# One strip of output rows for each head in the probability-times-value product of an adaLN attention and mixture-of-experts block

## The chip, the cores and the metric

The kernel runs on 8 cores of one Trainium2 chip (trn2). Every core computes one eighth of the output, 128 of 1,024 tokens, and nothing passes between cores. The metric is the device time of an execution in microseconds (us), taken for the slowest core. Lower is better. Names of engines: PE is TensorE (its matrix products; PEld its weight loads), ACT is ScalarE, DVE is VectorE, POOL is GpSimd, SP is SyncE, which here only issues transfers.

## The reference

```python
mod = silu(c) @ wmod                                  # six rows of 256: sa, ca, ga, sb, cb, gb
h = layernorm(x) * (1 + ca) + sa                      # x is 1024 x 256
q, k, v = split(h @ Wqkv + bqkv)                      # 16 query heads of 16, 4 groups of keys and values
scores = einsum('bqhd,bkhd->bhqk', q, k) / 16
out = einsum('bhqk,bkhd->bqhd', softmax(scores), v)   # 4 heads share a group's keys and values
x = x + ga * (out @ Wout + bout)
h = layernorm(x) * (1 + cb) + sb                      # then 8 experts of width 256, the best 2 of a token kept
x = x + gb * experts(h)
```

All is float32. A core computes keys and values of all 1,024 tokens, queries of its own 128, and the experts for its own 128.

## The kernel before, in words

Each engine has its own program, written out by hand, and runs it in order; engines meet at semaphores. The part around the change is attention. Its work is cut into four units u, one for each group of four heads, and a unit into eight key tiles kt of 128 tokens.

1. **Scores** (`unit_scores`, L959). For one key tile, PE multiplies the tile's keys with the shifted queries of four heads: 128 output rows are keys, 512 columns are 4 heads times 128 queries. Three PSUM banks take turns. (Unit 0 is done in two parts of two heads, 256 columns each.)
2. **Exponentials** (`exponentials`, L475). ACT takes a score bank and writes exponentials into `probs`, a ring of three buffers. Each buffer holds four key tiles, called a quad; there are 8 quads in all, two to a unit.
3. **Values** (`values`, L973). When a quad's exponentials are there, PE multiplies them with the values `v_op`. This operand is 32 columns wide (16 values, a one whose product is the softmax denominator, and zeros), so a product fills 32 output rows. Key tile j of the quad (j = 0 to 3) writes rows 32j to 32j+31 of bank 6, a strip. Each strip so holds a partial sum over two of the unit's eight key tiles, for 4 heads in 512 columns. A quad is four products of 512 columns.
4. **Evacuation** (`attention_out`, L483). After both quads of a unit ACT copies bank 6, 128 rows by 512 columns, into `attn_raw`.
5. **Head sums** (`head_rows`, L981). For each of the four heads, PE multiplies the head's 128 columns of `attn_raw` (as the stationary operand) with `add_parts`, a 0/1 matrix of 17 columns, which adds the four strips and turns rows into queries. The result lies in bank 7.
6. **Normalisation** (`normalise_heads`, L678 and L680). DVE divides by the denominators. After two units `attention_rows` (L988) transposes their result, and after four `project_out` (L1001) multiplies with the output weights.

Bank 7 also serves other small products ("shift" rows L946, copied by ACT at L466). They take turns in the order of the list `MISC`, and PE waits for `misc_free` before each. In the same stretch PE runs the score products for the row maxima (`half_scores`, L927, two a head), which DVE reduces (L669); ACT, DVE and POOL split expert weights into a high and a low part (L489, L691, L368). POOL's last instruction (L326) is needed by the second layer norm.

The order of PE's work is the table `BETWEEN`: for each score step it lists what PE does behind the next step's scores, such as `("norm", 0)` for `head_rows(0)` or `("values", 2)`. The last unit's tail stands outside: `values(7)`, `project_out(0)`, `head_rows(3)`, 4 products that only keep PE busy (`keep_warm`, L832), `attention_rows(1)`, one more of those, and `project_out(1)`.

A float32 product appears in the trace as two passes over its columns, each with a weight load and a MATMUL record of its own (a pass is one record). A transpose is one pass.

Of the kernel before, what the change touches and what calls it, by code (L numbers as in the profile page):

```python
# [16 lines left out]
P = 128  # L17
T = 1024
D = 256
KT = T // P  # L20
C = D // P
BLK = 512
H, G, HD = 16, 4, 16
KV = G * HD
HPG = H // G
QKV = D + 2 * KV
EXPERTS, INNER = 8, 256
# [10 lines left out]
VW = 32  # L38
QUADS = KT // 4
PROB_BUFS = 3  # L40
# [29 lines left out]
WARM_UP = 30  # L70


SUMS = HD + 1
FIRST = C + P + EXPERTS + EXPERTS * EXPERTS + SUMS
ROWS = QKV + D + EXPERTS


def adaln_block(nc, first, x, wmod_a, wmod_b, wqkv, rows, wout, rwt, bgu, bdown, wgu, wdown, out):

    with ExitStack() as ctx:  # L80
        def sb(name, shape, dt=F32):
            return ctx.enter_context(nc.sbuf_tensor(name, shape, dt))
# [4 lines left out]

        first_sb = sb("first_sb", [P, FIRST])
        c_col = first_sb[:, 0:C]
        ident = first_sb[:, C:C + P]  # L90
        expert_rows = first_sb[:, C + P:C + P + EXPERTS]
        lower = first_sb[:, C + P + EXPERTS:FIRST - SUMS].rearrange("p (e j) -> p e j", e=EXPERTS)
        add_parts = first_sb[:, FIRST - SUMS:FIRST]
        x_sb = sb("x_sb", [P, KT, D])
        w_mod_b = sb("w_mod_b", [P, C, 4 * D])
        w_qkv = sb("w_qkv", [P, C, QKV])
# [24 lines left out]
        def w_down(e):  # L121
# [33 lines left out]
        v_op = sb("v_op", [P, KT, G, VW])  # L155
        neg_half = sb("neg_half", [P, H, HALVES])
        max_parts = sb("max_parts", [P, H, 2])
        probs = sb("probs", [P, PROB_BUFS, 4, BLK])
        attn_raw = sb("attn_raw", [P, 2, BLK])
# [19 lines left out]
        pick = sb("pick", [P, EXPERTS, P], F32R)  # L179
# [17 lines left out]
        ps = ctx.enter_context(nc.psum_tensor("ps", [P, 8, BLK], F32))  # L197
# [24 lines left out]
        max_full, max_done, max_joined, shift_hi, shift_lo, misc_full, misc_free, q_exp_ready = map(  # L222
            sem, ("max_full", "max_done", "max_joined", "shift_hi", "shift_lo", "misc_full", "misc_free", "q_exp_ready"))
        score_full, exp_done, pv_done, attn_evac, norm_step = map(
            sem, ("score_full", "exp_done", "pv_done", "attn_evac", "norm_step"))
# [16 lines left out]
        def misc_count(what):  # L242
            return MISC.index(what) + 1
# [5 lines left out]
        def score_step(u, kt, part):  # L249

            return KT * (u + (1 if u or part else 0)) + kt
# [149 lines left out]
        def _(act):  # L401
# [76 lines left out]
            def attention_out(u):  # L478
                act.wait_ge(pv_done, QUADS * (u + 1))
                if u >= 2:  # L480

                    act.wait_ge(misc_full, misc_count(("norm", u - 2)))
                nc.scalar.copy(attn_raw[:, u % 2, :], ps[:, 6, :]).then_inc(attn_evac, 1)  # L483

            def gu_high_part(i):

# [6 lines left out]
            for (u, part), unit in BETWEEN.items():  # L493
                for kt in range(KT):
                    exponentials(u, kt, part)
                    if (u, part, kt) == (0, 1, 1):
                        act.wait_ge(gates_full, 2 * C)
                        nc.scalar.copy(gates_raw[:, :, :], ps[:, 6, :].rearrange("p (b d) -> p b d", b=2)).then_inc(gates_evac, 1)
                    for i in HIGH_AT.get((u, part, kt), ()):
                        gu_high_part(i)  # L500
                    if u and kt == 3:
                        attention_out(u - 1)
                    for what, *which in unit[kt]:
                        if what == "shift":
                            shifted_queries(*which)

            attention_out(G - 1)

            act.wait_ge(proj_full, 1)
# [312 lines left out]
        def _(pe):  # L822
            def columns(col, w, at):

                for c in range(C):
                    last = nc.tensor.matmul(col, w[:, c, at:at + P], silu_rep[:, c, 0:1], start=(c == 0), stop=(c == C - 1))  # L826
                return last
# [11 lines left out]
            for i in range(2 * C):  # L839
                last = columns(ps[:, 7, i:i + 1], w_mod_a, i * P)  # L840
# [5 lines left out]
            def mod_b_column(bank, i):  # L846

                pe.wait_ge(mod_b_in, 16)
                return columns(ps[:, bank, i % C:i % C + 1], w_mod_b, D + i * P)
# [43 lines left out]
            for c in range(C):  # L893
                last = nc.tensor.matmul(ps[:, 6, 0:D], hT[:, c, 0:P], w_qkv[:, c, 0:D], start=(c == 0), stop=(c == C - 1))
# [14 lines left out]
            for c in range(C):  # L909
                last = mod_b_column(2, c)  # L910
# [23 lines left out]
            def misc_free_before(what):  # L934
                n = MISC.index(what)
                if n:
                    pe.wait_ge(misc_free, n)
# [24 lines left out]
            def values(quad):  # L962

                u, part = divmod(quad, QUADS)
                pe.wait_ge(exp_done, score_step(u, 4 * (part + 1), 1))
                if part == 0 and u:
                    pe.wait_ge(attn_evac, u)
                if quad == 0:

                    pe.wait_ge(v_ones, 2)  # L970
                    pe.wait_ge(gates_evac, 1)
                for j in range(4):
                    last = nc.tensor.matmul(ps[j * VW:(j + 1) * VW, 6, :], v_op[:, 4 * part + j, u, :],  # L973
                                            probs[:, quad % PROB_BUFS, j, :], start=(part == 0), stop=(part == QUADS - 1))
                last.then_inc(pv_done, 1)

            def head_rows(u):
                misc_free_before(("norm", u))
                pe.wait_ge(attn_evac, u + 1)
                for i in range(HPG):  # L980
                    last = nc.tensor.matmul(ps[:, 7, i * VW:i * VW + SUMS], attn_raw[:, u % 2, i * P:(i + 1) * P], add_parts,  # L981
                                            start=True, stop=True)
                last.then_inc(misc_full, 1)

            def attention_rows(c):
                misc_free_before(("attnT", c))
# [22 lines left out]
            def gate_chunk(b, c):  # L1009
# [24 lines left out]
            head_scores(3)  # L1034
            gate_chunk(0, 0)
            steps = {"head": head_scores, "values": values, "shift": shift_rows, "norm": head_rows, "attnT": attention_rows,
                     "gate": gate_chunk, "scale": mod_b_scales, "residual": residual}
            order = [(u, kt, part) for u, part in BETWEEN for kt in range(KT)]
            unit_scores(*order[0])
            for n, (u, kt, part) in enumerate(order):  # L1040
                if n + 1 < len(order):
                    unit_scores(*order[n + 1])
                for what, *which in BETWEEN[u, part][kt]:
                    steps[what](*which)
            values(QUADS * G - 1)
            pe.wait_ge(max_done, HALVES * H)
            project_out(0)
            head_rows(G - 1)
            keep_warm(2, 4)
            attention_rows(1)  # L1050
# [21 lines left out]
            for c in range(C):  # L1072
                last = nc.tensor.transpose(ps[:, (7, 2)[c], 0:P], x1n[:, c * P:(c + 1) * P], ident)
# [6 lines left out]
            for c in range(C):  # L1080
                last = nc.tensor.matmul(ps[:, 7, 2 * P:2 * P + EXPERTS], h2T[:, c, :], rw_t[:, c, :], start=(c == 0),
                                        stop=(c == C - 1))
# [112 lines left out]
```

## Time and profile before

| | |
|---|---|
| median of 3 runs | 95.80 us (95.67 to 96.03) |
| profiled execution, its own time | 95.71 us |
| span of the slowest core in it (core 3) | 93.9 us (8 cores: 92.5 to 93.9) |
| busy, core 3 | PE 86.4 us, DVE 58.5, ACT 48.0, POOL 42.8 |
| granted PE clock, mean of core 3 | 0.995 of full speed |
| values, L973 | 64 passes, 8.3 us busy |
| head sums, L981 | 32 passes |

The span runs from a core's first to its last instruction; 1.8 us of the execution's own time lie outside it. The rows below are of core 3. A MATMUL record lasts longer than the distance between two of them, since one starts while the last one's results still drain; so where the text counts PE time it uses the distance between starts. Times in windows and starts are counted from the span's begin.

### The profile page before, as it was taken

The page shows a single profiled execution, that of the slowest core. Times are in us where ns is not written, and L with a number is a line of the kernel's source. Part 1 is how long each engine was busy: PE and PEld are TensorE (multiplying, and loading weights), DVE is VectorE, ACT ScalarE, POOL GpSimd, SP SyncE. Part 2 cuts the span into 40 slices and gives each one's busy share as a digit, 9 for nine tenths or more (in the row PEclk, how much of TensorE's full clock was granted, in tenths as well). Part 3 has the DMA queues.
Part 4 walks back from the last instruction along what each step waited for, and adds up shares of the span by engine and source line. Part 5 has one row for each costly group of instructions (what it writes and reads, how often), then busy time and mean ns, then how long its engine had stood idle before and what let it go on. Part 6 is the DMA issues. An engine that isn't in the chain of part 4 may idle for free.

```text
span 93.9 us, 1639 instructions; the slowest of 8 cores (92.5 to 93.9 us)
## 1 busy us (share of the span) xinstructions
PE 86.4 (92%) x537; PEld 67.1 (71%) x537; DVE 58.5 (62%) x167; ACT 48.0 (51%) x108; POOL 42.8 (46%) x46
## 2 busy tenths in 40 slices
PE   5999499999989999999999999999999999999960
PEld 5999498979968986446745437267998787788840
DVE  0560787597898899799768370843485793347120
ACT  5000223584686899897559778420232634436310
POOL 7931321200099979999998898393200000000000
PEclk9999999999999999999999999999999999999997
DMA  2699998988999202992000000000000000000001
GB/s 52 116 80 232 372 204 255 383 331 328 349 311 293 105 3 59 415 311 108 0 7 0 0 0 0 0 3 7 0 0 0 0 0 0 0 3 0 0 0 56
DMA packets 2648, 10.29 MB, mean 110 GB/s; under 512 B 440, under 2 KB 704, under 8 KB 1744
## 3 DMA queue, kind: packets, MB, share of 16 engines
q1 hardware_dynamic: 2640, 10.19, 35.4%
q8 instruction: 4, 0.07, 0.3%
q14 instruction: 4, 0.03, 0.1%
HBM read 10.06 MB, written 0.13 MB: 109 GB/s over the span
## 4 chain that ended last, share of the span: by engine, by line
PE 69%; DMA 9%; ACT 9%; DVE 7%; issue 2%; SPq 1%; DVEq 0%
DMA w_mod_a<-in_wmod_a 9%; PE ps L973 8%; PE ps L959 8%; PE ps L1119 7%; PE ps L832 5%; PE ps L927 4%; PE ps L870 4%; PE ps L981 4%; PE ps L1096 4%; PE ps L1101 4%; PE ps L1097 4%; DVE neg_half L669 4%; ACT probs L475 4%; PE ps L826 3%; PE ps L1065 2%
## 5 line engine op out<-in xcount | busy, mean ns | idle before, releaser
L669 DVE TENSOR_REDUCE neg_half<-ps 128x1 f32<-128x512 f32 x32 | 20.4, 684 | 2.9 <-PE ps L927 2.7
L475 ACT ACTIVATE probs<-ps 128x512 f32<-128x512 f32 (+1 forms) x40 | 18.7, 526 | 4.5 <-PE ps L959 4.5
L832 PE MATMUL ps<-warm 128*128 128x128 f32 x108 | 15.6, 299 | 1.0 <-DVE warm L599 1.0
L832 PEld LDWEIGHTS ps<-warm 128*128 128x128 f32 x108 | 14.4, 211 | 1.1 <-DVE warm L599 1.0
L959 PE MATMUL ps<-queries,keys 128*128 128x512 f32 (+1 forms) x40 | 14.1, 411 | 0.4 <-ACT probs L475 0.4
L959 PEld LDWEIGHTS ps<-queries,keys 128*128 128x128 f32 x40 | 7.1, 188 | 7.6 <-ACT probs L475 4.2
L368 POOL TENSOR_TENSOR queries<-early,gu_high 128x512 fp32r<-128x512 f32 x8 | 10.8, 1374 | 2.7 <-DVE gu_high L691 2.7
L927 PE MATMUL ps<-keys,queries 128*128 128x512 f32 x32 | 11.5, 422 | 0.0
L326 POOL TENSOR_TENSOR rstd<-var_eps,minus_half 128x2 f32<-128x2 f32 (+1 forms) x5 | 3.7, 735 | 10.8 <-DVE var_eps L571 10.8
L973 PE MATMUL ps<-probs,v_op 128*32 128x512 f32 x64 | 8.3, 603 | 0.0
L411 ACT ACTIVATE early<-x_sb,minus_mean,rstd 128x256 f32<-128x256 f32 x4 | 2.4, 600 | 9.1 <-DVE minus_mean L588 9.1
L539 ACT COPY probs<-ps 128x256 f32<-128x256 f32 x8 | 3.0, 372 | 7.8 <-PE ps L1110 7.7
L792 DVE SCALAR_TENSOR_TENSOR probs<-probs,ps 128x256 f32<-128x256 f32 x8 | 3.3, 417 | 5.4 <-ACT probs L532 5.4
L1096 PE MATMUL ps<-gu_high,keys 128*128 128x512 f32 x16 | 6.4, 400 | 0.0
L927 PEld LDWEIGHTS ps<-keys,queries 128*128 128x128 f32 x32 | 5.8, 188 | 0.8 <-issue 0.2
L691 DVE CAST gu_high<-early 128x512 fp32r<-128x512 f32 x8 | 5.6, 747 | 0.0
L368 POOL TENSOR_TENSOR gu_low_own<-gu_first,gu_high 128x512 fp32r<-128x512 f32 x4 | 5.1, 1283 | 0.7 <-ACT gu_high L489 0.6
L981 PEld LDWEIGHTS ps<-first_sb,attn_raw 128*128 128x128 f32 x32 | 3.9, 191 | 1.6 <-ACT queries L466 0.9
L1101 PE MATMUL ps<-gu_high,keys 128*128 128x512 f32 x16 | 5.0, 394 | 0.0
L564 DVE BATCH_NORM_STATS2 stats<-x_sb 128x6 f32<-128x256 f32 x8 | 3.0, 416 | 3.2 <-DMA x_sb<-in_x 3.2
L336 POOL TENSOR_SCALAR b_gu_raw<-b_gu_raw 40x256 f32<-40x256 f32 x1 | 0.9, 854 | 8.8 <-PE ps L927 8.8
L527 ACT ACTIVATE probs<-ps 128x256 f32<-128x256 f32 x8 | 3.1, 388 | 3.0 <-PE ps L1101 3.0
(141 smaller groups left out, 168.2 us busy)
## 6 DMA issues: line engine op xcount, KB each, us to landing
early<-in_wgu SPq DMA_DIRECT2D x3, 1024.0 KB, 6.8
x_sb<-in_x SPq DMA_DIRECT2D x4, 256.0 KB, 8.3
w_mod_b<-in_wmod_b SPq DMA_DIRECT2D x1, 1024.0 KB, 10.4
gu_first<-in_wgu SPq DMA_DIRECT2D x1, 1024.0 KB, 12.6
w_mod_b<-in_wdown SPq DMA_DIRECT2D x1, 1024.0 KB, 6.4
gu_first<-in_wdown SPq DMA_DIRECT2D x1, 1024.0 KB, 7.8
w_mod_a<-in_wmod_a SPq DMA_DIRECT2D x1, 512.0 KB, 8.6
w_qkv<-in_wqkv SPq DMA_DIRECT2D x1, 384.0 KB, 8.6
```

The costliest lines, as they stand in the source:

```text
L368: nc.gpsimd.tensor_tensor(gu_low[e][:, c, :], w_gu[e // 2][:, e % 2, c, :], gu_high[:, e, c, :].bitcast(F32), ALU.subtract).then_inc(gu_lo, 1)
L475: nc.scalar.activation(probs[:, quad % PROB_BUFS, kt % 4, cols], ps[:, MAX_BANKS + n % SCORE_BANKS, cols], ACT.Exp, scale=1.0 / HD).then_i ...
L669: nc.vector.tensor_reduce(neg_half[:, n, half:half + 1], ps[:, at % MAX_BANKS, :], AXIS_X, ALU.max, negate=True).then_inc(max_done, 1)
L691: nc.vector.tensor_copy(gu_high[:, e, c, :], w_gu[e // 2][:, e % 2, c, :]).then_inc(gu_hi_dve, 1)
L832: nc.tensor.matmul(ps[:, bank, 0:P], warm[:, :], warm[:, :], start=True, stop=True)
L927: nc.tensor.matmul(ps[:, at % MAX_BANKS, :], q_max[:, g, i, :], k_op[:, g // 2, half * BLK:(half + 1) * BLK], start=True, stop=True).then_ ...
L959: nc.tensor.matmul(ps[:, MAX_BANKS + n % SCORE_BANKS, cols], k_op[:, u // 2, kt * P:(kt + 1) * P], q_exp[:, u, heads, :].rearrange("p i t ...
L973: last = nc.tensor.matmul(ps[j * VW:(j + 1) * VW, 6, :], v_op[:, 4 * part + j, u, :], probs[:, quad % PROB_BUFS, j, :], start=(part == 0), ...
L981: last = nc.tensor.matmul(ps[:, 7, i * VW:i * VW + SUMS], attn_raw[:, u % 2, i * P:(i + 1) * P], add_parts, start=True, stop=True)
L1096: nc.tensor.matmul(ps[:, bank, :], h2_high[:, c, :], gu_high[:, e, c, :], start=False, stop=False)
L1101: last = nc.tensor.matmul(ps[:, bank, :], h2_low[:, c, :], gu_high[:, e, c, :], start=False, stop=(c == C - 1))
L1119: last = nc.tensor.matmul(ps[:, 0, 0:D], actT[:, e % 2, c, :], w_down(e)[:, c, :], start=False, stop=(e == EXPERTS - 1 and c == IC - 1))
```

## The change

Values: the strip is now chosen by the head, not by the key tile. For key tile j of a quad PE runs four products of 128 columns, one for each head i, into rows 32i to 32i+31 and columns 0 to 127 of bank 6. All eight key tiles of a unit add into the same place. A quad is 16 products of 128 columns. When a unit is done, strip i holds the whole sum of head i.

The evacuation copies 128 columns. The head sums become one transpose of 128 x 128, which yields the same layout in bank 7 (head i at column 32i). `add_parts` goes, and with it 17 of 219 columns of the first transfer.

```diff
-                nc.scalar.copy(attn_raw[:, u % 2, :], ps[:, 6, :]).then_inc(attn_evac, 1)
+                nc.scalar.copy(attn_raw[:, u % 2, 0:P], ps[:, 6, 0:P]).then_inc(attn_evac, 1)
...
                 for j in range(4):
-                    last = nc.tensor.matmul(ps[j * VW:(j + 1) * VW, 6, :], v_op[:, 4 * part + j, u, :],
-                                            probs[:, quad % PROB_BUFS, j, :], start=(part == 0), stop=(part == QUADS - 1))
+                    kt = 4 * part + j
+                    for i in range(HPG):
+                        last = nc.tensor.matmul(ps[i * VW:(i + 1) * VW, 6, 0:P], v_op[:, kt, u, :],
+                                                probs[:, quad % PROB_BUFS, j, i * P:(i + 1) * P], start=(kt == 0),
+                                                stop=(kt == KT - 1))
                 last.then_inc(pv_done, 1)
...
-                for i in range(HPG):
-                    last = nc.tensor.matmul(ps[:, 7, i * VW:i * VW + SUMS], attn_raw[:, u % 2, i * P:(i + 1) * P], add_parts,
-                                            start=True, stop=True)
-                last.then_inc(misc_full, 1)
+                nc.tensor.transpose(ps[:, 7, 0:P], attn_raw[:, u % 2, 0:P], ident).then_inc(misc_full, 1)
...
-        "first": np.concatenate([c_col, np.eye(P, dtype=np.float32), pick, lower, add_parts], axis=1),
+        "first": np.concatenate([c_col, np.eye(P, dtype=np.float32), pick, lower], axis=1),
```

On PE, from the end of unit 2's head sums to the projection, these instructions stand in a row before (a product's name is its output and inputs, then the rows and columns of its output; x4 counts equal ones):

```order
L981 MATMUL ps<-first_sb,attn_raw 128x17 x4
L959 MATMUL ps<-queries,keys 128x512 x2
L988 MATMUL ps<-first_sb,attn 128x128
L973 MATMUL ps<-probs,v_op 32x512 x8
L1001 MATMUL ps<-w_out,attnT 128x256
L981 MATMUL ps<-first_sb,attn_raw 128x17 x4
L832 MATMUL ps<-warm 128x128 x4
L988 MATMUL ps<-first_sb,attn 128x128
```

And now, at the same place (lines have moved up by two in the file, but L973 and L981 keep their numbers):

```order
L981 MATMUL ps<-first_sb,attn_raw 128x128
L957 MATMUL ps<-queries,keys 128x512 x2
L986 MATMUL ps<-first_sb,attn 128x128
L973 MATMUL ps<-probs,v_op 32x128 x32
L999 MATMUL ps<-w_out,attnT 128x256
L981 MATMUL ps<-first_sb,attn_raw 128x128
L830 MATMUL ps<-warm 128x128 x4
L986 MATMUL ps<-first_sb,attn 128x128
```

Nothing changed its place; 8 products of 512 columns became 32 of 128, and each four head sums became one transpose. On ACT, around the copy of unit 1's result, before:

```order
L475 ACTIVATE probs<-ps 128x512 x7
L483 COPY attn_raw<-ps 128x512
L475 ACTIVATE probs<-ps 128x512
L466 CAST queries<-ps 128x512
L475 ACTIVATE probs<-ps 128x512 x7
```

And now:

```order
L473 ACTIVATE probs<-ps 128x512 x7
L481 COPY attn_raw<-ps 128x128
L473 ACTIVATE probs<-ps 128x512
L464 CAST queries<-ps 128x512
L473 ACTIVATE probs<-ps 128x512 x7
```

Only the copy's size differs.

## Rows read from the trace of the kernel before

**Rows 1.** Page, part 4: chain that ended last, by engine and line.

```profile
PE 69%; DMA 9%; ACT 9%; DVE 7%; issue 2%; SPq 1%; DVEq 0%
```

**Rows 2.** Chain in order of time, 44 to 59: start us, us, what.

```profile
43.95 0.60 ACT queries L466
...
44.59 1.06 PE ps L981 x8
...
46.67 0.99 PE ps L973 x8
...
52.06 1.06 PE ps L981 x8
...
57.84 0.80 PE ps L981 x8
```

**Rows 3.** ACT's timeline: start, us, what, [idle before, releaser].

```profile
46.02 1.09 ACT L475 ACTIVATE probs<-ps 128x512 f32<-128x512 f32 x2 [0.98 <-PE ps L959]
48.14 2.07 ACT L475 ACTIVATE probs<-ps 128x512 f32<-128x512 f32 x4 [1.04 <-PE ps L959]
...
54.59 2.07 ACT L475 ACTIVATE probs<-ps 128x512 f32<-128x512 f32 x4 [1.10 <-PE ps L959]
...
59.00 1.08 ACT L475 ACTIVATE probs<-ps 128x512 f32<-128x512 f32 x2 [0.53 <-PE ps L959]
```

**Rows 4.** PE's timeline, 59 to 64.5 us.

```profile
59.43 1.92 PE L973 MATMUL ps<-probs,v_op 128*32 128x512 f32 x16
61.28 0.70 PE L1001 MATMUL ps<-w_out,attnT 128*128 128x256 f32 x2
62.15 1.04 PE L981 MATMUL ps<-first_sb,attn_raw 128*128 128x17 f32 x8 [0.17 <-ACT attn_raw L483]
63.03 1.14 PE L832 MATMUL ps<-warm 128*128 128x128 f32 x8
64.01 0.27 PE L988 MATMUL ps<-first_sb,attn 128*128 128x128 f32 x1
```

**Rows 5.** Line L973, window 38.1 to 38.5: ns min/median/max, first and last start.

```profile
L973 PEld LDWEIGHTS ps<-probs,v_op x8: 106/108/109, 38.2 to 38.2; 128*32 128x32 f32 x8
L973 PE MATMUL ps<-probs,v_op x4: 617/617/617, 38.2 to 38.2; 128*32 128x512 f32 x4
```

**Rows 6.** Timelines of PEld and PE at the same step.

```profile
38.20 0.16 PEld L973 LDWEIGHTS ps<-probs,v_op 128*32 128x32 f32 x8 [0.24 <-issue]
38.20 1.06 PE L973 MATMUL ps<-probs,v_op 128*32 128x512 f32 x8
```

**Rows 7.** PE's timeline and line L946, a transpose of four heads.

```profile
43.32 0.60 PE L946 MATMUL ps<-first_sb,qx 128*128 128x128 f32 x4
L946 PEld LDWEIGHTS ps<-first_sb,qx x4: 138/139/141, 43.1 to 43.5; 128*128 128x128 f32 x4
L946 PE MATMUL ps<-first_sb,qx x4: 270/272/272, 43.3 to 43.6; 128*128 128x128 f32 x4
```

**Rows 8.** Copies out of PSUM by ACT: 512, 256 and 128 columns.

```profile
L483 ACT COPY attn_raw<-ps x4: 586/587/590, 42.4 to 61.4; 128x512 f32<-128x512 f32 x4
L539 ACT COPY probs<-ps x8: 372/372/373, 78.4 to 89.1; 128x256 f32<-128x256 f32 x8
L553 ACT COPY scoreT<-ps x1: 237/237/237, 75.9 to 75.9; 8x128 f32<-8x128 f32 x1
```

**Rows 9.** DVE's timeline in the tail.

```profile
63.22 0.18 DVE L678 RECIPROCAL rden<-ps 128x4 f32<-128x4 f32 x1 [1.28 <-PE ps L981]
63.44 0.22 DVE L680 TENSOR_TENSOR attn<-ps,rden 128x64 f32<-128x64 f32 x1
```

**Rows 10.** POOL's timeline in the tail.

```profile
60.24 1.42 POOL L368 TENSOR_TENSOR queries<-early,gu_high 128x512 fp32r<-128x512 f32 x1 [1.97 <-DVE gu_high L691]
61.62 2.67 POOL L368 TENSOR_TENSOR keys<-early,gu_high 128x512 fp32r<-128x512 f32 x2
66.32 0.57 POOL L326 TENSOR_TENSOR rstd<-var_eps,minus_half 128x1 f32<-128x1 f32 x1 [2.03 <-DVE var_eps L571]
```

More of the change, by code:

```diff
@@ L70 @@
 WARM_UP = 30
-SUMS = HD + 1
-FIRST = C + P + EXPERTS + EXPERTS * EXPERTS + SUMS
+FIRST = C + P + EXPERTS + EXPERTS * EXPERTS
 ROWS = QKV + D + EXPERTS
@@ L91, in adaln_block @@
         expert_rows = first_sb[:, C + P:C + P + EXPERTS]
-        lower = first_sb[:, C + P + EXPERTS:FIRST - SUMS].rearrange("p (e j) -> p e j", e=EXPERTS)
-        add_parts = first_sb[:, FIRST - SUMS:FIRST]
+        lower = first_sb[:, C + P + EXPERTS:FIRST].rearrange("p (e j) -> p e j", e=EXPERTS)
         x_sb = sb("x_sb", [P, KT, D])
@@ L1163 @@
     lower = np.tile(np.tri(EXPERTS, k=-1, dtype=np.float32).reshape(1, -1), (P, 1))
-    add_parts = np.tile(np.eye(VW, SUMS, dtype=np.float32), (P // VW, 1))
     c_col = np.asarray(L0_c).reshape(C, P).T
```

## The prediction, made before the changed kernel was run

> **What bounds the kernel now.** I read the chain of waits first. It gives PE 69% of the span and ACT 9% [rows 1], so what PE does not do saves time wherever the chain runs over it. The question is then whether the chain runs over the changed lines. In order of time it does: three of the four head sums (L981) of units 0 to 2 are pieces of it, 1.06, 1.06 and 0.80 us, and so is each values step (L973), about 1.0 us [rows 2]. The fourth head sum, 1.04 us, lies in the tail, where PE works one dependent step after another [rows 4]. Next I read ACT's own timeline, since ACT would be the next engine to bind: its exponentials stood idle 0.98, 1.04, 1.10 and 0.53 us for PE's scores [rows 3], so between 44 and 59 us it follows PE and is not full.
>
> **Values: same streaming, four times the passes.** The trace shows that the four strips work at once. In a values step all eight weight loads start within 0.05 us (0.16 us of loads less one record of 0.109 [rows 5, 6]), and four MATMUL records start with them, though each lasts 617 ns [rows 5]. The other four follow when those have streamed: the whole is 1.06 us, less one record of 0.617 is 0.44 us between two rounds [rows 5, 6]. Four rounds behind each other give (1.92 - 0.617)/3 = 0.434 [rows 4, 5]. So a pass of 512 columns takes 0.434 us, a column 0.85 ns, and a pass of 128 columns 0.108 us, if nothing but columns counts. A step had 2 rounds, 0.87 us; it gets 8 rounds of 128 columns (16 products, two passes each, four strips at once), 8 x 0.108 = 0.87 us. The columns balance exactly; what may be added is a cost for each round, of which there are 6 more in a step.
>
> What can a round cost more? Each round needs a new load in every strip. A load's record is 106 to 109 ns [rows 5], as long as the new pass, so it matters whether a record's length holds up the next pass. In the full array it does not: the four transposes of L946, 128 columns each, take (0.60 - 0.27)/3 = 0.11 us each, with load records of 139 ns [rows 7]. A strip's load record is shorter than that. Lower bound: 0.108 a round, nothing added. Upper bound: load and pass one behind the other, 0.109 + 0.108 = 0.217, which adds 0.87 us a step. I take the row of L946, whose passes are of the same length and whose loads are hidden: 0.11 a round, 8 x 0.11 = 0.88, so 0.01 to 0.02 us more a step. Eight steps, of which six lie behind 44 us and two before, add 0.15 us; all are on PE's chain.
>
> The Trainium skill, "TensorE: Matmul & The Clock Gate", Part 3 (The mechanism), speaks against this: weight loads overlap running matmuls only where the row group differs, and all four strips here use all rows. By that, every round would show its load. Its section Part 2 also names a background weight buffer as a second way. The trace disagrees with the first rule for strips: the second four loads of a step start 0.05 us after the first, under passes that still stream. I therefore give the rule a small chance, in the second rival below.
>
> **Head sums: eight passes become one.** A head sum is 4 products of 17 columns, two passes each. The eight passes of the last one start at 62.15 and the next line's first at 63.03, 0.88 us or 0.11 a pass [rows 4], far more than 17 columns need at 0.85 ns: their loads of 128 columns set it. The transpose is one pass, 0.11 us by L946 [rows 7]. Saved: 0.77 to 0.78 us of PE, four times.
>
> Of units 0 to 2, what is late next?
> - Unit 0 (44.59). The chain goes on to two scores and ACT's exponentials at 46.02, which had waited 0.98 us [rows 3]. That covers 0.78. DVE's maxima are fed by the same PE row and move with it. PE's start at 44.59 hangs on ACT's copy of queries [rows 2] and stays. Gain 0.78.
> - Unit 1 (52.06). Everything up to it has moved by 0.78, ACT's copy included, which itself waited for PE's transposes. The next exponentials had waited 1.10 us [rows 3]. Gain 0.78, 1.56 so far.
> - Unit 2 (57.84, whose records begin at 57.67). The last two exponentials had waited 0.53 us [rows 3], less than 0.78. But the shorter copy (below) takes 0.34 us out of ACT ahead of them. 0.53 + 0.34 = 0.87 covers it barely; I count 0.70. So 2.26 for the three.
>
> DVE's reciprocal and ACT's other work in this stretch have slack. POOL must finish its three low parts before the layer norm's L326: it began them at 60.24 after 1.97 us of waiting for DVE, needs 1.42 + 2.67 = 4.1 us, and was idle 2.03 us before 66.32 [rows 10]. DVE's casts come behind the head sums and move up with them, so POOL moves up, but its earlier parts could hold it to about 58.3 (60.24 less 1.97). Then it ends at 62.4, and L326 is wanted at 66.3 - 3.2 = 63.1. It isn't late, by 0.7 us.
>
> **The evacuation.** ACT's copy of 512 columns takes 587 ns; one of 128 columns takes 237 [rows 8] (8 rows instead of 128). From 587 and 372 at 256 columns, 0.84 ns a column, it would be 264. I take 0.25, saved 0.34. In the middle that is ACT's slack, used above. In the tail it is on the path, between the last values and the head sum. There PE has its own work, the projection from 61.28 to about 61.9, and the transpose can't pass it. So 0.32 is saved.
>
> **The tail.** Head sum at 62.15, keep-warm products at 63.03, L988 at 64.01 [rows 4]. With one pass, the eight warm passes start 0.11 behind the transpose and L988 starts 0.11 + 0.98 = 1.09 us behind it, instead of 1.86. Would DVE be late instead? It takes 63.22 to 63.66, 0.44 us [rows 9]; the transpose's record is 0.27 long [rows 7], so attention is ready 0.27 + 0.05 + 0.44 = 0.76 behind, before 1.09. Saved 0.77. Behind L988 nothing is changed. The gate-up and expert products take their full time.
>
> **The sum.** 2.26 + 0.32 + 0.77 - 0.15 = 3.2 us. The smaller first transfer is hidden. Profiled execution: 95.71 - 3.2 = 92.5; the median of the runs stands 0.1 above it, 92.6. I keep 0.1 us back for a wait in the middle that I have not found, and say 92.7. Its own range, from 3.5 us (values cost nothing, unit 2 counts full) to 2.3 us (a values step costs 0.05 us more than taken, 0.4 in all, and unit 2 loses 0.5), is 92.3 to 93.5.
>
> **Rivals.**
> 1. *The middle gives the gain back.* PE is earlier, but ACT, at eight exponentials and two copies a unit, or DVE's maxima, set the pace. Then only the tail's 1.09 stays, and part of the middle, 94.2 to 94.7. For it: ACT runs four exponentials without a gap at 48.14 and at 54.59 [rows 3]; unit 2's idle is short. Against it: the idle times of rows 3 add up to 3.65 us, more than 2.3.
> 2. *Each round shows its load* (slower). Place: every round of L973. Price: up to 0.109 us a round [rows 5], 0.87 a step, 7.0 for eight steps; less 3.3 saved, the time is 95.8 + 3.7 = 99.5. A half-hidden load, 0.03 a round (the first round of a step has a record of 617 ns and the others 592, 0.025 apart), gives 1.6 and 94.2. It decides between faster and slower at 3.3/64 = 0.052 us a round. For it: a load's record is as long as the pass that must cover it. Against it: L946 [rows 7], and the second loads of a step lying wholly under its first passes.
> 3. *PE can't be fed* (slower). A step now has 64 instructions, loads and passes, for 0.87 us: 0.027 us for a pair. The trace shows pairs at 0.007 us each, but only eight of them, which stood ready while PE waited [rows 6]; in a row that lasts it shows no more than a pair in 0.11 us. From (0.87 + 3.3/8)/32 = 0.040 us a pair the change loses. At 0.06 a pair a step takes 1.9 us, 8 us more, and the kernel 101. The Trainium skill ("TensorE: Matmul & The Clock Gate", Part 1, Wait — 56ns, not 53.3ns?) puts 62 ns on a matmul where its sequencer decodes it in firmware; by that the time would be near this one.
> 4. *It doesn't do what it says.* The head sums go, but the chain moves to another wait at once, and nothing is gained: 95.6. I see no such wait in the tail.
>
> **How the numbers follow.** Forecast (92.3 to 93.5): 0.62. Rival 1: 0.14. Rival 2 half hidden, about 94.2: 0.08; in full, or in any part beyond 0.052: 0.07. Rival 3: 0.04. Rival 4: 0.05. A measurement of this kernel tells 0.5%, 0.48 us, from no change. Faster: 0.62 + 0.14 + 0.08 and nothing of the rest, 0.84. Same: 0.05. Slower: 0.11. The range takes in rival 1 and the half-hidden load and a little below the forecast's own: 92.1 to 94.9.
>
> **What would show it.** In the changed trace: 256 records of L973, 1.0 to 1.1 us a step; rounds 0.11 apart, where rival 2 shows 0.14 to 0.22, and rival 3 shows starts of passes spread evenly over a round and not in fours. L981 has 4 records. The copy takes 0.25. ACT's idle before the exponentials shrinks, and about 2 us lie between the old and the new start of the last values step, 3.2 between the ends. The prediction is wrong if a values step takes over 1.4 us, or if ACT's idle times stay and PE waits for it or for POOL's L326.

## The result, and the profile after

The changed kernel takes 92.61 us (median of 4 runs, 92.38 to 92.71), beside it the kernel before 95.91 (4 runs, 95.67 to 96.91). The ratio is 0.967 with an interval of 0.965 to 0.970, so 2.9 to 3.4 us less. The forecast was 92.7 us, in a range of 92.1 to 94.9. The profiled execution took 92.59 us; its slowest core is core 0.

From the page of the changed kernel: its first line, part 1 (busy us, share, instructions), part 4 by engine, and of part 5 the row of DVE's casts.

```profile
span 90.8 us, 1967 instructions; the slowest of 8 cores (89.9 to 90.8 us)
...
PE 84.6 (93%) x701; PEld 70.6 (78%) x701; DVE 61.1 (67%) x167; ACT 46.9 (52%) x108; POOL 43.1 (47%) x46
...
PE 80%; ACT 8%; DVE 8%; issue 2%; DVEq 0%
...
L689 DVE CAST gu_high<-early 128x512 fp32r<-128x512 f32 x8 | 8.3, 1086 | 0.0
```

PE is busy 1.8 us less than before and holds more of the chain, 80% against 69% [rows 1]. DVE is busy 2.6 us more in all, although its work is the same; the last row shows where, and the page of the kernel before shows what it was there:

```profile
L691 DVE CAST gu_high<-early 128x512 fp32r<-128x512 f32 x8 | 5.6, 747 | 0.0
```

The chain of waits of the changed kernel between 44 and 62 us (start us, us, what), to be laid beside [rows 2]:

```profile
44.75 0.33 PE ps L981
...
46.02 1.01 PE ps L973 x32
...
51.44 0.33 PE ps L981
51.77 1.01 PE ps L973 x32
...
56.49 0.12 PE ps L981
...
56.63 0.20 DVE rden L676
...
56.85 0.23 DVE attn L678
...
57.13 0.33 PE ps L986
57.46 1.88 PE ps L973 x64
...
59.98 0.15 PE ps L981
```

Each head sum is now one pass of 0.12 to 0.33 us where eight took 0.80 to 1.06. A values step is still a piece of 1.0 us, with 32 records in it. The chain still runs over the same lines of PE. At unit 2 it now passes through DVE's division (L676, L678) on its way from the head sum to L986; the section on the prediction shows that this wait was there before too.

ACT's timeline, with the idle time before each group in brackets, answers [rows 3]:

```profile
45.35 1.08 ACT L473 ACTIVATE probs<-ps 128x512 f32<-128x512 f32 x2 [0.15 <-PE ps L957]
47.50 2.07 ACT L473 ACTIVATE probs<-ps 128x512 f32<-128x512 f32 x4 [1.06 <-PE ps L957]
...
53.24 2.07 ACT L473 ACTIVATE probs<-ps 128x512 f32<-128x512 f32 x4 [0.38 <-PE ps L957]
...
55.86 2.24 ACT L473 ACTIVATE probs<-ps 128x512 f32<-128x512 f32 x4
```

The idle times 0.98, 1.10 and 0.53 have become 0.15, 0.38 and nothing. The 1.04 before the second group stayed (1.06), since no head sum lies ahead of it. ACT's waits were the room into which PE's gain could go, and most of it is used.

Where the time went is best seen from start to start of MATMUL records. This table has the median over the eight cores of the profiled execution, in us. It begins at the first head sum; "last projection" is the second pair of `project_out`.

| stretch | before | after | less | forecast |
|---|---|---|---|---|
| first to second head sum | 7.474 | 6.684 | 0.790 | 0.74 |
| second to third | 5.604 | 4.890 | 0.714 | 0.74 |
| third to fourth | 4.477 | 3.496 | 0.981 | 0.98 |
| fourth to last projection | 2.515 | 1.731 | 0.784 | 0.77 |
| sum | 20.07 | 16.80 | 3.27 | 3.24 |
| last projection to end | 29.24 | 29.24 | 0.00 | 0 |

The forecast's column is the prediction's terms put where they fall: 0.78, 0.78, 0.70 and 0.77 for the head sums, 0.32 for the copy in the third to fourth, and 0.04 off for the two values steps in each of the first three stretches (entries are rounded, the sum is not). From the start to the first head sum it is 43.6 us before and 44.1 after, and 44.0 to 44.4 in the nine experiments below that keep strips in turn, one of which has the code of before up to that place. This early part differs from execution to execution, and the experiments are compared from the first head sum on. In some executions of either kernel single cores were granted less clock and the whole took some per cent longer; a "measured" time below is the median of all executions, a ratio leaves those out, and the stretches of the profiled execution say more than either.

### The profile page after: what moved, and what is told of

Its sections match the earlier page's. It is cut to its first block, busy times and chain, and to the rows that moved or that the text cites. A ratio compares the mean times of both kernels' runs of the same rounds, so it can differ in the third digit from the quotient of the medians.

```text
span 90.8 us, 1967 instructions; the slowest of 8 cores (89.9 to 90.8 us)
## 1 busy us (share of the span) xinstructions
PE 84.6 (93%) x701; PEld 70.6 (78%) x701; DVE 61.1 (67%) x167; ACT 46.9 (52%) x108; POOL 43.1 (47%) x46
## 4 chain that ended last, share of the span: by engine, by line
PE 80%; ACT 8%; DVE 8%; issue 2%; DVEq 0%
PE ps L830 16%; PE ps L973 9%; PE ps L957 8%; PE ps L1117 8%; PE ps L925 5%; PE ps L868 5%; PE ps L1094 4%; PE ps L1095 4%; PE ps L1099 4%; DVE neg_half L667 4%; PE ps L824 3%; ACT probs L473 3%; PE ps L1063 2%; PE ps L1108 2%; PE ps L944 2%; ACT gu_high L487 2%
## 5 line engine op out<-in xcount | busy, mean ns | idle before, releaser
L830 PE MATMUL ps<-warm 128*128 128x128 f32 x108 | 17.0, 317 | 1.0 <-DVE warm L597 1.0
L830 PEld LDWEIGHTS ps<-warm 128*128 128x128 f32 x108 | 15.9, 230 | 1.1 <-DVE warm L597 1.0
L973 PE MATMUL ps<-probs,v_op 128*32 128x128 f32 x256 | 8.4, 275 | 0.0
L689 DVE CAST gu_high<-early 128x512 fp32r<-128x512 f32 x8 | 8.3, 1086 | 0.0
L324 POOL TENSOR_TENSOR rstd<-var_eps,minus_half 128x2 f32<-128x2 f32 (+1 forms) x5 | 3.7, 735 | 9.4 <-DVE var_eps L569 9.4
L973 PEld LDWEIGHTS ps<-probs,v_op 128*32 128x32 f32 x256 | 6.6, 110 | 1.6 <-issue 0.8
```

The source lines that it names most:

```text
L689: nc.vector.tensor_copy(gu_high[:, e, c, :], w_gu[e // 2][:, e % 2, c, :]).then_inc(gu_hi_dve, 1)
L830: nc.tensor.matmul(ps[:, bank, 0:P], warm[:, :], warm[:, :], start=True, stop=True)
L973: last = nc.tensor.matmul(ps[i * VW:(i + 1) * VW, 6, 0:P], v_op[:, kt, u, :], probs[:, quad % PROB_BUFS, j, i * P:(i + 1) * P], start=(kt ...
```

## The experiments

Edits are shown against the changed kernel unless something else is said. What is expected, and by which theory or rival, stands ahead of each measurement.

### Terms of the sum: the copy, the head sums, the values

**The copy back to 512 columns.**

```diff
-                nc.scalar.copy(attn_raw[:, u % 2, 0:P], ps[:, 6, 0:P]).then_inc(attn_evac, 1)
+                nc.scalar.copy(attn_raw[:, u % 2, :], ps[:, 6, :]).then_inc(attn_evac, 1)
```

> The changed kernel (92.6 us) with the copy of bank 6 at 512 columns again, of which 384 are not used; nothing else. Theory: the copy is 0.32 us shorter by the change (266 against 587 ns) and this counts in full only in the tail; in units 0 and 1 ACT has 0.5 and 0.1 us to spare behind it, in unit 2 it moves the last exponentials by less than 0.1. So 92.6 + 0.32 + 0.05 to 0.15 = 93.0 to 93.1. Rival (the copy is on the path in all four units): 92.6 + 4 x 0.32 = 93.9. Rival (the tail's copy is hidden behind the projection products): 92.6 to 92.7.

Measured: 92.98 us (92.64 to 93.97), ratio to before 0.975 (0.966 to 0.984). Over the stretches it is 0.29 us longer than the changed kernel: 0.32 in the third to fourth (3.817 against 3.496), 0.01 in the middle, and 0.045 less in the stretch behind the fourth, where DVE is less late (see the tail below). ACT's timeline in the tail of this kernel (core 0):

```profile
59.45 0.59 ACT L481 COPY attn_raw<-ps 128x512 f32<-128x512 f32 x1 [1.31 <-PE ps L973]
```

It is 0.59 us on the path between the last values and the transpose, where the changed kernel's copies have this row (its line L481, ns min/median/max, first and last start):

```profile
L481 ACT COPY attn_raw<-ps x4: 265/266/268, 42.6 to 59.4; 128x128 f32<-128x128 f32 x4
```

The difference, 587 [rows 8] less 266, is 0.32 us, and it is what the stretch shows. So the copies of units 1 and 2 lie in ACT's slack and the fourth counts in full. The copy of unit 0, at 42.6, lies ahead of the stretches, and whether it counts isn't shown.

**The transpose eight times.**

```diff
-                nc.tensor.transpose(ps[:, 7, 0:P], attn_raw[:, u % 2, 0:P], ident).then_inc(misc_full, 1)
+                for _ in range(8):
+                    last = nc.tensor.transpose(ps[:, 7, 0:P], attn_raw[:, u % 2, 0:P], ident)
+                last.then_inc(misc_full, 1)
```

> The changed kernel with each head sum's transpose run eight times over, so that PE spends eight passes as before, 0.11 us each. Theory (the gain is PE's passes in the head sums): 0.77 us four times, less what unit 2 and the tail can hide, 92.6 + 2.7 to 3.1 = 95.3 to 95.7. Rival (the middle's gain came from elsewhere, such as ACT's shorter copy): the tail's 0.77 and at most 0.5 more, 93.4 to 93.9.

Measured: 96.87 us (95.42 to 97.69), ratio 1.002 (0.996 to 1.008): by whole times this one edit takes the gain back. The four stretches grow by 0.76, 0.77, 0.76 and 0.72 us, 3.01 of the 3.27. From its chain (core 3), the four places:

```profile
44.88 1.09 PE ps L982 x8
...
52.31 1.10 PE ps L982 x8
...
58.14 0.89 PE ps L982 x8
...
62.39 0.92 PE ps L982 x8
```

and from its ACT timeline the waits that come back:

```profile
46.25 1.09 ACT L473 ACTIVATE probs<-ps 128x512 f32<-128x512 f32 x2 [0.92 <-PE ps L957]
...
54.88 2.07 ACT L473 ACTIVATE probs<-ps 128x512 f32<-128x512 f32 x4 [1.14 <-PE ps L957]
...
59.29 1.09 ACT L473 ACTIVATE probs<-ps 128x512 f32<-128x512 f32 x2 [0.52 <-PE ps L957]
```

0.92, 1.14 and 0.52 stand within 0.06 us of 0.98, 1.10 and 0.53 in [rows 3]. A pass more or less at a head sum is ACT's idle time more or less, and the last projection moves with it.

**The kernel before with one transpose for its head sums.** Its values and copy are the old ones. It leaves out the sum over the four strips, so its output is not the reference's; it serves for its time alone. Against the kernel before:

```diff
-                for i in range(HPG):
-                    last = nc.tensor.matmul(ps[:, 7, i * VW:i * VW + SUMS], attn_raw[:, u % 2, i * P:(i + 1) * P], add_parts,
-                                            start=True, stop=True)
-                last.then_inc(misc_full, 1)
+                nc.tensor.transpose(ps[:, 7, 0:P], attn_raw[:, u % 2, 0:P], ident).then_inc(misc_full, 1)
```

> The kernel before (95.8 us) with its values and its copy of 512 columns as they were, and each head sum replaced by one transpose of the first 128 columns. This leaves out the sums over the strips of all heads. Theory: all of the gain but the copy's 0.37 and with no added cost of the values: 95.85 - 2.2 - 0.77 = 92.9. It should stand 0.1 us below the changed kernel with the long copy, which is the values' added 8 x 0.015. Rival (the new values step itself gains something): this one is slower than the long-copy one, 93.2 or more. Rival (the values cost more than 0.015 a step): this one is below the long-copy one by 0.3 or more.

Measured: 94.0 us (93.0 to 94.39), ratio 0.982 (0.969 to 0.994). As a whole time that is above the expectation, but not through the changed part. The windows view of its slowest core, core 6 (window, us, busy of PE, PEld, DVE, ACT, POOL with counts, granted clock, DMA share, GB/s):

```profile
10.00:20.00 10.00, 9.93 (x75) 9.77 (x74) 6.15 (x28) 3.23 (x6) 2.40 (x3) 0.83 0.97 301
```

The mean clock granted was 0.83 of full speed in this stretch, so a part of it ran at the lower of the two levels; that is 24 us before any line of the change runs. That core spans 92.2 us, the other seven 89.6 to 91.2. The four stretches are 0.83, 0.74, 0.69 and 0.83 us shorter than before, 3.08 in all. From the first head sum to the last projection this kernel takes 16.99 us and the one with the long copy 17.09; the two differ in the values alone. That is 0.10 us for six steps (0.037, 0.031 and 0.031 for two steps each), 0.016 us a step.

### The values step: what feeds the strips

The new values step as PEld's and PE's timelines of the changed kernel show it (columns as in [rows 6]), then its line for the whole kernel (records, ns min/median/max, first and last start):

```profile
38.33 0.81 PEld L973 LDWEIGHTS ps<-probs,v_op 128*32 128x32 f32 x32 [0.25 <-issue]
...
38.33 1.08 PE L973 MATMUL ps<-probs,v_op 128*32 128x128 f32 x32
```
```profile
L973 PEld LDWEIGHTS ps<-probs,v_op x256: 106/110/111, 38.3 to 59.0; 128*32 128x32 f32 x128
L973 PE MATMUL ps<-probs,v_op x256: 272/273/298, 38.3 to 59.1; 128*32 128x128 f32 x128
```

A step is 1.08 us against 1.06 [rows 6], with 32 passes of 128 columns in place of 8 of 512. The loads' starts span 0.81 - 0.11 = 0.70 us, and a load's record is as long as the distance between rounds (0.109), so each strip's loads follow one another while its passes run.

**Strip by strip.** The two loops are exchanged, so that eight passes in a row go to one strip.

```diff
-                for j in range(4):
-                    kt = 4 * part + j
-                    for i in range(HPG):
+                for i in range(HPG):
+                    for j in range(4):
+                        kt = 4 * part + j
```

> The changed kernel with the two loops of a values step exchanged: all four key tiles of head 0, then of head 1, and so on, so eight passes for one strip stand in a row. The sum is the same. Theory A (strips have queues deep enough to hold 16 instructions, so that the order among strips doesn't matter): 92.6, rounds 0.109 us. Theory B (PE looks about 8 instructions ahead in a strip): strip s starts s times 0.44 us late, a step takes 3 x 0.44 + 0.87 + 0.17 = 2.4 us instead of 1.03, 92.6 + 8 x 1.3 = 103. Theory C (no overlap of strips beyond the next product): 32 passes in a row but for the seams, about 3.2 us a step, 92.6 + 8 x 2.3 = 111. Some of it can hide behind DVE before 44 us. I hold B for likeliest, since the sequencer's next wait in the changed kernel comes when some 36 of a step's 64 instructions are still to run.

Measured: 104.12 us (103.21 to 105.18), ratio 1.081 (1.078 to 1.085). PE's timeline (core 3) at the second step:

```profile
42.86 2.46 PE L973 MATMUL ps<-probs,v_op 128*32 128x128 f32 x32
```

and the same line in the window 42.80 to 43.32 us:

```profile
L973 PEld LDWEIGHTS ps<-probs,v_op x5: 106/110/110, 42.9 to 43.2; 128*32 128x32 f32 x5
L973 PE MATMUL ps<-probs,v_op x4: 272/273/297, 42.9 to 43.2; 128*32 128x128 f32 x4
```

In the first 0.46 us a single strip works: four of its passes start, 0.11 us apart, and the fifth at 43.324. The next strip's first load comes at 43.328, 0.467 us behind the first. The step takes 2.46 us where A expected 1.03 and full serial work would take 32 x 0.109 = 3.5. From the first head sum to the last projection the kernel is 7.8 us longer, 1.3 for each of the six steps. These are B's numbers (2.4 us a step, 103 us). The reading that fits them: PE takes instructions in their order and holds a few for a strip that is still busy; once that many wait, the ones for idle strips stand behind them. Eight passes less the five that had started leave three waiting, with their loads.

**Two in a row.** The same order with only two products, four passes, in a row for a strip.

```diff
-                for j in range(4):
-                    kt = 4 * part + j
-                    for i in range(HPG):
+                for j0, i, j1 in [(x, y, z) for x in range(2) for y in range(HPG) for z in range(2)]:
+                        j = 2 * j0 + j1
+                        kt = 4 * part + j
```

> The changed kernel, but each head's strip gets the products of two key tiles in a row (four passes, eight instructions) before the next head's. In the strip-by-strip run, with eight passes in a row, the next strip began 0.47 us after the last, when four of a strip's eight passes had started; a step took 2.46 us. Theory (a strip can hold four passes that wait behind a running one, and PE's row moves on as long as they fit): four in a row cost nothing, step 1.03 us, 92.6 us. Rival (any product behind one of the same strip holds the row up until it starts): each turn of a strip delays the next strips by 0.1 to 0.3 us, a step takes 1.5 us or more and the kernel 96 or more.

Measured: two runs, 92.58 us in the profiled execution and 94.59. The stretches are 0.14 us longer in all (0.19 in the three with values steps, 0.05 less behind the fourth head sum). Its step (core 1):

```profile
38.12 1.12 PE L973 MATMUL ps<-probs,v_op 128*32 128x128 f32 x32
```

1.12 against 1.08: four passes in a row cost a step 0.04 us, eight cost it 1.38. Here three passes of a strip wait behind its first, and the next strip is hardly held up. Both runs so give the same estimate: about three passes of a strip can wait behind the running one. Six or seven in a row were not tried.

### What is late next in the tail

**Three keep-warm products instead of four.**

```diff
-            keep_warm(2, 4)
+            keep_warm(2, 3)
             attention_rows(1)
```

> The changed kernel with three keep-warm products in place of four ahead of attention_rows(1). In the changed kernel's trace DVE is through with the division at 60.75 and PE through with the warm products at 60.85, so the two are nearly level, and DVE is late because its last cast ends after the head sum. Theory: DVE takes over as the bound, 0.05 us gained, 92.55: no measurable change. Rival (the warm products set the time alone): 0.22 us, 92.4. Rival (PE's clock falls with the gap): slower, 93.5 or more.

Measured: 93.79 us (92.34 to 94.6), ratio 0.965 (0.962 to 0.968). The stretch from the fourth head sum to the last projection is 1.715 us against 1.731, 0.02 less where two passes, 0.22, were taken out. The cover was gone already: from the end of DVE's division to the start of L986 it is 0.15 us here and 0.15 in the changed kernel, against 0.25 in the kernel with the long copy, where the warm passes set the start (medians over the cores). So DVE sets L986 in the changed kernel too. The granted clock was 0.995 or more on every core, so the rival of a falling clock fell. DVE's timeline in the changed kernel:

```profile
52.16 3.72 DVE L689 CAST gu_high<-early 128x512 fp32r<-128x512 f32 x3
...
57.71 2.69 DVE L689 CAST gu_high<-early 128x512 fp32r<-128x512 f32 x3
60.31 0.17 DVE L676 RECIPROCAL rden<-ps 128x4 f32<-128x4 f32 x1
60.52 0.23 DVE L678 TENSOR_TENSOR attn<-ps,rden 128x64 f32<-128x64 f32 x1
```

Three casts that took 2.20 us before now take 2.69, and end just as the reciprocal begins. Before, DVE stood idle 1.28 us there [rows 9]; now its casts reach up to it, and the reciprocal has no idle time in front.

**The last cast moved behind `attention_columns(1)`.** It keeps the three warm products; POOL's last low part moves behind its L324.

```diff
-HIGH_AT_DVE = ((8, 9), (10, 11, 12), (13, 14, 15))
+HIGH_AT_DVE = ((8, 9), (10, 11, 12), (13, 14))
...
-            for i in range(GU_HIGH_FIRST, EXPERTS * C):
+            for i in range(GU_HIGH_FIRST, EXPERTS * C - 1):
                 gu_low_part(i)
 
             inverse_deviation(PAIRS, slice(KT, KT + 1))
+            gu_low_part(EXPERTS * C - 1)
...
             attention_columns(1)
+            gu_high_part(15)
```

> As the run with three keep-warm products, and DVE's last cast (part 15) is moved behind attention_columns(1), where DVE was idle 0.79 us; POOL does the matching low part after its power for the layer norm. Theory: the reciprocal starts as soon as the transpose is done (0.15 us earlier), and attention_rows(1) 0.2 us earlier than in the changed kernel: 92.4. Rival: the moved cast delays the layer norm's statistics, as it runs beside POOL and then takes 1.2 us in place of 0.55: 92.6 to 93.0.

Measured: 93.48 us (93.23 to 96.65), ratio 0.975 (0.972 to 0.977), above both times expected (92.4, and 92.6 to 93.0 by the rival). The stretch to the last projection shrinks to 1.61, as it should with DVE free. But the part behind it grows from 29.24 to 30.15 us. Timelines of core 2, DVE's first:

```profile
58.68 0.18 DVE L677 RECIPROCAL rden<-ps 128x4 f32<-128x4 f32 x1 [1.24 <-PE ps L983]
...
62.22 1.35 DVE L574 TENSOR_SCALAR gates_raw<-x_sb,mean_var,rstd 128x256 f32<-128x256 f32 x1 [0.69 <-POOL rstd L324]
```
```profile
62.15 1.27 POOL L366 TENSOR_TENSOR keys<-early,gu_high 128x512 fp32r<-128x512 f32 x1
```

DVE's normalisation, which everything behind waits for, takes 1.35 us. It starts at 62.22, just after POOL began its low part at 62.15, and ends 0.15 us behind it. The moved cast took 0.42 us and ended before the statistics began, so the expectation's rival had the wrong place.

**The same, with POOL's last low part only after the experts have begun.** The version above plus

```diff
             inverse_deviation(PAIRS, slice(KT, KT + 1))
+            pool.wait_ge(gu_full, 3)
             gu_low_part(EXPERTS * C - 1)
```

> As the run with the cast moved, but POOL does its moved low part only when the third expert's products are done. In the run before, this part ran from 62.15 beside DVE's normalisation for the second layer norm, which took 1.35 us in place of 0.41, and the time from the projection to the end grew from 29.24 to 30.15 us. Theory (the two engines hold each other up on SBUF, and that is all of the 0.9 us): 29.24 again, and head sum to projection 1.61 as there instead of 1.73, so 92.6 - 0.1 = 92.5. Rival (the moved cast itself, or POOL's later order, costs the 0.9): 93.4 again.

Its timelines (core 2), DVE's first:

```profile
62.85 0.41 DVE L575 TENSOR_SCALAR gates_raw<-x_sb,mean_var,rstd 128x256 f32<-128x256 f32 x1 [0.69 <-POOL rstd L324]
```
```profile
69.85 1.30 POOL L366 TENSOR_TENSOR keys<-early,gu_high 128x512 fp32r<-128x512 f32 x1 [7.03 <-PE ps L1102]
```

With nothing of POOL beside it the same instruction takes 0.41 us, and the part behind the projection is 29.24 again, while the 1.61 is kept. So the loss was the two engines at once, not the order of the work. By the stretches this version is 0.12 us better than the changed kernel; by whole times the two can't be told apart: 95.93 us (92.56 to 96.14) against 95.78 (92.72 to 96.09) for the changed kernel beside it.

**The changed kernel twice more,** beside these versions.

> The changed kernel once more, as it is, to be compared with the others on the same chip: 92.6 us, 0.967 of the kernel before.

> The changed kernel as it is, beside the other on the same chip: 92.6 us.

Measured: 93.43 us (92.42 to 95.94), ratio 0.966 (0.964 to 0.969), and 95.78, ratio 0.963 (0.942 to 0.985). The ratio of the first result holds. The four stretches of both repeats are those of the table to within 0.01 us.

## Why the prediction came out right, and which of its steps did not hold

**What bounds it.** Held in the main. PE's chain ran over the changed lines and still does; at unit 2 it isn't PE alone (below). What PE no longer does came off the end.

**Values.** The time of a step held: 0.01 to 0.02 us more a step was forecast, 0.016 is measured between two kernels that differ in the values alone (0.02 by the timelines' 1.08 and 1.06). Rivals 2 and 3 fell with it. Rounds lie 0.109 us apart (0.108 by columns), so no load shows; rival 2 named 0.14 to 0.22. And 32 passes with 32 loads are fed in 0.87 us. What the prediction did not see is the condition for it: that the order of the products alternates the strips. Its working asked what a round costs and never what the order is worth. With the same products strip by strip, the change would have been a loss of 8%.

**Head sums.** Forecast were 0.78, 0.78, 0.70 and 0.77, 3.03 in all. Seven passes more in the changed kernel cost 0.76, 0.77, 0.76 and 0.72 (3.01); one pass in place of eight in the kernel before brought 0.83, 0.74, 0.69 and 0.83 (3.08). The sum held. In the table the first stretch gained 0.05 us more and the second 0.03 less than forecast, which stays open.

The term of unit 2, 0.70, came out, but not by its reason. The prediction took it from the exponentials' wait of 0.53 us, which a gain of 0.78 would use up. What binds there is a path that it left out: the head sum's last result, DVE's division, and the transpose L988, which stands ahead of the values. In the kernel before:

```profile
57.67 0.96 PE L981 MATMUL ps<-first_sb,attn_raw 128*128 128x17 f32 x8
...
58.67 0.18 DVE L678 RECIPROCAL rden<-ps 128x4 f32<-128x4 f32 x1 [2.84 <-PE ps L981]
...
59.17 0.33 PE L988 MATMUL ps<-first_sb,attn 128*128 128x128 f32 x1
```

The last result is there at 57.67 + 0.96 = 58.63, and L988 starts 0.54 us later. In the changed kernel the transpose lasts from 56.33 to 56.60 and L986 starts at 57.13, 0.53 later, over DVE's two pieces that the chain shows. The median over the cores is 0.535 us in both, and to 0.002 the same in the kernels with the long copy, with eight transposes and with the old values. So this stretch gains by as much as the last result of the head sum comes earlier, 0.96 - 0.27 = 0.69 us. Eight transposes have theirs after 1.03, as the last one streams 128 columns and not 17: so the same place shows 0.76 there and 0.69 here. That the deduction for ACT gave 0.70 was luck.

**The copy.** 0.25 us was forecast for 128 columns and 266 ns is measured, on the line through 587 and 372 (0.264). 0.32 saved in the tail and nothing in the middle: held. The saving in that row is 0.321 and not 0.34, with no consequence.

**The tail.** Transpose to L986 was forecast at 1.09 us and is 60.89 less 59.82, 1.07. The prediction's check of DVE, attention ready 0.76 behind the transpose, was off: it ends at 60.75, 0.93 behind, and L986 starts 0.14 behind that, a delay that the check did not count. PE's timeline of the changed kernel, to be laid beside [rows 4]:

```profile
57.39 1.95 PE L973 MATMUL ps<-probs,v_op 128*32 128x128 f32 x64
59.27 0.70 PE L999 MATMUL ps<-w_out,attnT 128*128 128x256 f32 x2
59.82 0.30 PE L981 MATMUL ps<-first_sb,attn_raw 128*128 128x128 f32 x1
59.96 1.06 PE L830 MATMUL ps<-warm 128*128 128x128 f32 x8
60.89 0.30 PE L986 MATMUL ps<-first_sb,attn 128*128 128x128 f32 x1
```

The cause is DVE's stretched casts, an effect the prediction did not have. DVE's 0.17 us and the 0.14 use up the cover of 0.33 (1.09 - 0.76), and DVE sets L986. The stretch takes 1.731 us where it takes 1.686 with DVE's casts out of the way (long copy), so about 0.04 of the gain was lost there. The term held all the same, 0.78 against 0.77, as without this loss it would have been 0.83. It is also the reason why one warm product less brings 0.02 us and not 0.22.

**POOL.** Forecast: it moves up and is not late, by 0.7 us. Its timeline in the changed kernel, against [rows 10]:

```profile
58.69 1.42 POOL L366 TENSOR_TENSOR queries<-early,gu_high 128x512 fp32r<-128x512 f32 x1 [0.36 <-DVE gu_high L689]
60.06 2.69 POOL L366 TENSOR_TENSOR keys<-early,gu_high 128x512 fp32r<-128x512 f32 x2
63.23 0.57 POOL L324 TENSOR_TENSOR rstd<-var_eps,minus_half 128x1 f32<-128x1 f32 x1 [0.47 <-DVE var_eps L569]
```

The slack fell from 2.03 to 0.47 us and still ends on DVE, so POOL isn't late. The parts start at 58.69, not 58.3. Another half microsecond taken out ahead of this place would find POOL as the bound.

**The sum.** 3.24 us forecast from the first head sum on, if only the six values steps there are counted, and 3.27 measured. The 0.1 us kept back for an unknown wait wasn't needed; the median came out at 92.61, by the sum's own 92.6. Rival 1 fell, as ACT's idle times in the middle shrank but never let ACT set the pace. Rival 4 fell with the time. Open is the stretch before the first head sum: its 43.6 us before and 44.1 after differ by more than the two values steps in it can, and it lies as late with the code of before in one other execution, so it says nothing of the change.

## What to carry to other kernels

A product of 128 columns cost its columns and little more when the strips of the array took turns: 16 products of 128 columns cost what 4 of 512 did, to 0.02 us a step, if the order of the code gives each strip a product before any strip gets the next. Fewer columns were not tried. So lay the sum where it is wanted in the end (one strip a head, all key tiles into one place), and save the products that only added parts together. Where another engine reads the result, count a group of products to its last result and not by its passes: that set the gain of unit 2. Before counting on idle time of an engine as cover, add what an earlier start makes it share: DVE's and POOL's long instructions, once pushed to the same moment, stretch each other.

## What the runs showed of the hardware beyond what was expected

**Each strip seems to have a queue of its own, of a few passes.** In turn, 32 pairs of load and pass were fed in 8 rounds of 0.109, 0.87 us (0.027 us a pair). With eight passes in a row for a strip, the next strip started 0.467 us late and the step took 2.46 us; with four in a row it took 1.12, against 1.08 with two in a row, which is the changed kernel's order. About three passes waiting for a strip is an estimate from these runs. Weight loads in strips overlap running passes of the same strip. The prediction took this from eight loads only; here are 256, with the rounds as short as the columns make them but for some 0.025 us behind the first of a step (its records last 0.297 us, the others 0.273). The rule in the Trainium skill, "TensorE: Matmul & The Clock Gate", Part 3 (The mechanism), that loads overlap only where the row group differs, doesn't fit these rows: all strips use the same rows, and rounds come 0.109 us apart with load records of 0.110.

**DVE and POOL stretch each other.** POOL in the changed kernel ran without a gap from 51.26 to 58.32:

```profile
51.26 7.06 POOL L366 TENSOR_TENSOR queries<-early,gu_high 128x512 fp32r<-128x512 f32 x5 [0.37 <-DVE gu_high L689]
```

In it lie DVE's three casts from 52.16, 1.24 us each. Before, POOL waited more, and the three casts from this place in DVE's timeline took 0.77 each:

```profile
53.53 2.31 DVE L691 CAST gu_high<-early 128x512 fp32r<-128x512 f32 x3
```

With POOL idle a cast takes 0.42 us (the moved one in the last version), and the normalisation takes 0.41 without POOL and 1.35 beside it. Each DVE instruction seems to wait for the POOL instruction under way: 1.24 us is near the 1.27 to 1.41 of a POOL low part, and the normalisation ended 0.15 us behind that part. The Trainium skill, "SBUF — State Buffer", section Who interferes with whom, says that DVE and GpSimd share a pair of ports under an exclusive lock, that DVE's `cast` and `tensor_scalar` can take it, and that the other engine then blocks fully; the trace agrees, with 0.41 against 1.35. That it is the ports and nothing else in POOL's work was not tried.
